# Decoder block in Bass: reordered group loop, potentials in token layout, and a last stage with VectorE's shift and a buffer per group

**Profile.** The page is one execution under the profiler, slowest core; times in us unless marked ns, Lnnn a source line. Parts: engine busy times, 40 slices in busy tenths (PEclk is TensorE's granted clock), DMA queues, the critical chain, the costliest instruction groups (busy, mean ns, idle before and its releaser), DMA issues.

```text
span 839.2 us, 20345 instructions
## 1 busy us (share of the span) xinstructions
PE 667.1 (79%) x6207; PEld 483.2 (58%) x6207; DVE 547.5 (65%) x1768; ACT 400.7 (48%) x860; POOL 346.7 (41%) x503
## 2 busy tenths in 40 slices
PE   5325788988988888989899899899892799999930
PEld 1212454754664665574575485485472799989930
DVE  3594557766765875874965865865876366656644
ACT  2001144546536536537436537445542477767726
POOL 2534056065155246245344425425416154544435
PEclk9555989999999999999999999999997799999975
DMA  7600000000000000000000000000023222222144
GB/s 250 217 0 14 0 21 21 2 8 26 6 0 29 10 0 26 13 0 23 16 0 19 19 0 19 19 0 19 19 100 78 63 63 73 67 66 65 56 169 151
DMA packets 32108, 36.68 MB, mean 44 GB/s; under 512 B 9690, under 2 KB 24987, under 8 KB 31808
## 3 DMA queue, kind: packets, MB, share of 16 engines
q1 hardware_dynamic: 23872, 23.09, 9.0%
q0 software_dynamic: 4608, 9.59, 3.4%
q10 hardware_dynamic: 3584, 3.48, 1.2%
HBM read 23.35 MB, written 12.76 MB: 43 GB/s over the span
## 4 chain that ended last, share of the span: by engine, by line
PE 50%; DVE 22%; issue 11%; POOL 7%; ACT 3%; DMA 3%; DVEq 2%; SPq 0%; POOLq 0%; ACTq 0%
PE bank L1465 13%; PE bank L1748 6%; PE bank L1758 5%; PE bank L1505 4%; DVE negmax L1140 3%; POOL rstd L728 3%; PE bank L1626 3%; PE bank L1553 2%; PE bank L1561 2%; PE bank L1595 2%; DVE xn L1025 2%; DVE stats L1016 2%; PE bank L1613 2%; PE bank L1634 2%; DVE x L1129 2%
## 5 line engine op out<-in xcount | busy, mean ns | idle before, releaser
L725 POOL TENSOR_SCALAR vare<-mv 128x1 f32<-128x1 f32 (+1 forms) x113 | 24.6, 218 | 287.5 <-DVE mv L1021 287.5
L642 ACT ACTIVATE hT<-bank,qT 128x128 f32<-128x128 f32 x288 | 82.1, 368 | 54.1 <-PE bank L1748 54.1
L829 POOL DMA_INDIRECT expert_out<-xa,v_sb x72 | 70.9, 985 | 87.4 <-DVE xa L1347 60.4
L1748 PE MATMUL bank<-xnT,qT 128*128 128x128 f32 x576 | 81.9, 286 | 2.3 <-DVE qT L1333 1.5
L770 POOL DMA_INDIRECT expert_in<-xb_rows,slot_u x72 | 72.5, 1007 | 21.2 <-issue 17.4
L1140 DVE TENSOR_REDUCE negmax<-bank 128x4 f32<-128x512 f32 x128 | 79.3, 681 | 2.7 <-PE bank L1595 2.7
L533 ACT ACTIVATE mix<-bank 128x512 f32<-128x512 f32 x128 | 66.1, 603 | 28.7 <-PE bank L1613 27.9
L1758 PE MATMUL bank<-w_t,hT 128*128 x576 | 76.9, 277 | 0.6 <-DVE xa L1340 0.5
L1748 PEld LDWEIGHTS bank<-xnT,qT 128*128 128x128 f32 x576 | 71.5, 195 | 8.2 <-DVE qT L1333 2.9
L728 POOL TENSOR_TENSOR rstd<-vare,minus_half 128x1 f32<-128x1 f32 (+1 forms) x113 | 70.5, 624 | 10.1 <-POOL vare L725 1.6
L1465 PE MATMUL bank<-xqT,w_qkv 128*128 128x512 f32 x144 | 72.3, 627 | 0.8 <-DVE kT L1053 0.8
(11 more groups left out here) (290 smaller groups left out, 1454.4 us busy)
## 6 DMA issues: line engine op xcount, KB each, us to landing
v_sb<-expert_in SPq DMA_DIRECT2D x72, 66.0 KB
ctxT<-in_ctxT SPq DMA_DIRECT2D x9, 256.0 KB, 2.9
w_t<-in_w_t ACTq DMA_DIRECT2D x1, 2064.0 KB, 8.2
xT_all<-in_xT SPq DMA_DIRECT2D x4, 512.0 KB, 5.6
x_all<-in_x SPq DMA_DIRECT2D x4, 512.0 KB, 9.0
w_t<-in_w_t SPq DMA_DIRECT2D x1, 2048.0 KB, 7.5
mix<-expert_out SPq DMA_DIRECT2D x4, 512.0 KB, 5.0
x_all<-expert_out SPq DMA_DIRECT2D x4, 512.0 KB, 8.2
```

The source lines that it names most:

```text
L642: ins = nc.scalar.activation(hx[j % 2][:, c, :], bank[2 + j % 2][:, c * P:(c + 1) * P], ACT.Gelu, bias=w1c[j % 2][:, FF + c:FF + c + 1])
L829: nc.gpsimd.indirect_dma_start(ys[:, :], bass.IndirectOffsetOnAxis(ap=tag[j % ROWS][:, HOME - P:HOME - P + 1].bitcast(U32), axis=0), ysb[j ...
L1748: ins = mm(bank[2 + j % 2][:, c * P:(c + 1) * P], w1c[j % 2][:, c * P:(c + 1) * P], xtT[j % 2], start=True, stop=True)
```

**Old kernel.**

| | before |
|---|---|
| time, median of 3 | 839.81 us |
| profiled execution | 841.11 us, span 839.2 us |
| PE (TensorE matmul) busy | 667.1 us, 79% |
| DVE (VectorE) busy | 547.5 us, 65% |
| ACT (ScalarE) busy | 400.7 us, 48% |
| POOL (GpSimd) busy | 346.7 us, 41% |
| mean granted clock of TensorE | 0.916 of full speed |

**Computes.**

```python
def first_sublayer(x):                       # L0_attn
    xn1 = layernorm(x, ln1_g, ln1_b)
    pot = xn1 @ w_pot + b_pot                # two "potentials" a token
    V, gamma = pot[..., 0], softplus(pot[..., 1]) + GAMMA_FLOOR
    # diagonal of the inverse of a tridiagonal matrix, by continued
    # fractions along the sequence, forward and backward: a_i = d_i - 1/a_{i-1}
    bk_features = bk_core_diag(V, gamma)
    x = x + bk_features @ w_bk + b_bk
    q, k, v = split_heads(layernorm(x, ln2_g, ln2_b) @ w_qkv + b_qkv)   # 8 heads of 64
    # W_t = exp(-gamma_t * DT) * W_{t-1} + ETA * outer(k_t, v_t); out_t = q_t @ W_t
    x = x + hebbian_scan(q, k, v, gamma) @ w_out + b_out
    return x + gelu(layernorm(x, ln3_g, ln3_b) @ w_ff1 + b_ff1) @ w_ff2 + b_ff2

x = _layernorm(x + first_sublayer(x))
x = _layernorm(x + cross_attention(x, ctx_1024, mask))   # 16 heads of 8, softmax
# mixture of 8 experts (128 -> 512 -> 128), the best 2 of them for each token
x = _layernorm(x + experts(x, Wr, W1, b1, W2, b2))
```

**Modification.** Potentials: each 128-token block of xT is now the stationary side of a matmul with two columns, so that the potentials come out with tokens on partitions, without copies, a trip through DMA and a transpose. The loads of x and xT alternate, and the small constants go by ScalarE's queue. Statistics and their power are done by quarters. `fill` are matmuls whose result nobody reads. Ahead of the groups, PSUM banks are handed out in turn, the decay matmul comes before the transposes, and the second group's first sums and norm come earlier. In the loop the order of the work changes on all engines, and the list of banks with it. The last stage has a buffer for each group, normalised in place and stored from there; GpSimd does two operations a group instead of four, VectorE computes the shift, and the first load and the last normalisation are split in halves.

In the diff, renamings (`BANK[...]` to `bank_of(g, ...)`) and declarations are left out.

```diff
-AHEAD = (["xh2T", "decay"] + [f"{n}{p}" for p in range(PAIRS) for n in ("q", "k")]
+AHEAD = (["decay", "xh2T"] + [f"{n}{p}" for p in range(PAIRS) for n in ("q", "k")]
...
-NTH_FIRST = {name: sum(BANK[m] == BANK[name] for m in AHEAD[:n]) for n, name in enumerate(AHEAD)}
-FIRST = [sum(BANK[m] == n for m in AHEAD) for n in range(NB)]
+BANK_FIRST = {name: n % NB for n, name in enumerate(AHEAD)}
+BANK_FIRST.update((name, BANK[name]) for name in ("kf", "cv", "xh3T"))
+NTH_FIRST = {name: sum(BANK_FIRST[m] == BANK_FIRST[name] for m in AHEAD[:n]) for n, name in enumerate(AHEAD)}
+
+
+def bank_of(g, name):
+    return (BANK_FIRST if g is None else BANK)[name]
+
+
+FIRST = [sum(BANK_FIRST[m] == n for m in AHEAD) for n in range(NB)]
...
-        acc = [x1, x1b, xbk, cumg]
+        acc = [x1, x1b, xbk, cumg, x2, xheb, xn, decay]
...
+            [sb(f"{name}{m}", [P, T] + dims) for m in range(G)]
...
-        out_tiles = [x2, xb]
...
         def _(sp):
-            for dst, src in PRE_LOADS:
-                sp.dma_start(dst, src).then_inc(pre_loaded, 16)
             for q in range(4):
                 part = slice(q * 2 * GT, (q + 1) * 2 * GT)
-                sp.dma_start(xT_all[:, part], A["xT"][:, part]).then_inc(xT_loaded[q], 16)
-            for q in range(4):
                 sp.dma_start(x_all[:, 8 * q:8 * q + 8, :],
                              A["x"][:, 8 * q:8 * q + 8, :]).then_inc(x_loaded[q], 16)
+                sp.dma_start(xT_all[:, part], A["xT"][:, part]).then_inc(xT_loaded[q], 16)
             for dst, src in LOADS:
...
+            def rows_back(g, first, last):
+                return sp.dma_start(two_rows[g][:, first:last, :, :].rearrange("p t k n -> p t (k n)"),
+                                    both[:, g * T + first:g * T + last, :])
+
+            rows_back(0, 0, 2).then_inc(y_back_part, 16)
+            rows_back(0, 2, T).then_inc(y_back[0], 16)
+            for g in range(1, G):
+                rows_back(g, 0, T).then_inc(y_back[g], 16)
...
                 sp.sem_inc(sp_held, 1)
-                sp.dma_start(A["out"][:, g * T:g * T + T, :], out_tiles[g % 2][:, :, :]).then_inc(stored[g % 2], 16)
+                if g + 1 == G:
+                    sp.wait_ge(rest_out, 1)
+                sp.dma_start(A["out"][:, g * T:g * T + T, :], acc[g][:, :, :]).then_inc(stored[g % 2], 16)
             for n in range(2):
...
-            for n in range(G):
-                act.wait_ge(zrow_mm, n + 1)
-                nc.scalar.activation(zpot_row[:, n * GT:(n + 1) * GT], bank[n % 2][0:2, :],
-                                     ACT.Copy).then_inc(zrow_copied, 1)
-
-            act.wait_ge(zrow_copied, G)
-            for n in range(2):
-                act.dma_start(zpot_seq[SEQS * n:SEQS * n + SEQS, :],
-                              zpot_row[n:n + 1, :].rearrange("a (s p) -> a s p", p=P)
-                              ).then_inc(zseq_loaded, 16)
-            act.wait_ge(zseq_loaded, 32)
-            for dst, src in EXPERT_LOADS:
-                act.dma_start(dst, src).then_inc(experts_loaded, 16)
-
+            for dst, src in PRE_LOADS:
+                act.dma_start(dst, src).then_inc(pre_loaded, 16)
             act.wait_ge(z_ready, 1)
             nc.scalar.activation(zabs[:, :], zpot[:, 1, :], ACT.Abs).then_inc(abs_done, 1)
             act.wait_ge(abs_done, 1)
             nc.scalar.activation(zln[:, :], zabs[:, :], ACT.Exp, scale=-1.0).then_inc(exp_done, 1)
             act.wait_ge(exp_done, 1)
             nc.scalar.activation(zabs[:, :], zln[:, :], ACT.Ln, bias=1.0).then_inc(zln_ready, 1)
+            act.wait_ge(weights_loaded, 16 * len(LOADS))
+            for dst, src in EXPERT_LOADS:
+                act.dma_start(dst, src).then_inc(experts_loaded, 16)
             act.wait_ge(bias_ready, 4)
...
-            turned_and_decay(None)
+            act.wait_ge(green_ready, 1)
+            drain(None, "decay", decay[:, :, :].rearrange("p t n -> p (t n)"), ACT.Exp, scale=-DT)
+            drain(None, "xh2T", xqT[:, :])
...
                 drain(g, "xaT", xnT[:, :])
                 keys(g, 0)
                 queries(g, 1)
+                queries_high(g)
                 keys(g, 1)
-                queries_high(g)
                 queries(g, 2)
-                keys(g, 2)
                 placed_queries(g, 0)
                 placed_queries(g, 2)
                 queries(g, 3)
...
                 heb_copy(g, 3)
                 drain(g, "xbT", xnT[:, :])
+                nc.scalar.activation(act_warm[:, :], minus_half[:, 0:1], ACT.Gelu_apprx_tanh)
                 act.wait_ge(xn_ready[LNB], ln_nth(g, T - 1) + 1)
                 nc.scalar.activation(xb_rows[1][:, :, 0:P], xb[:, :, :], ACT.Copy).then_inc(xb_copied, 1)
                 act.wait_ge(below_ready, g + 1)
                 nc.scalar.activation(ratio[:, :], below[:, :], ACT.Exp).then_inc(ratio_ready, 1)
+                drain(g, "xh3T", xnT[:, :])
                 keys_high(g)
                 context_values(g)
-                drain(g, "xh3T", xnT[:, :])
 
...
-                act.wait_ge(rstdc_ready, g + 1)
-                if g >= 2:
-                    act.wait_ge(stored[g % 2], 16 * (g // 2))
-                for t in range(T):
-                    ins = nc.scalar.activation(out_tiles[g % 2][:, t, :], acc[g % 4][:, t, :], ACT.Identity,
-                                               scale=rstdc[g % 4][:, t:t + 1], bias=shiftc[g % 4][:, t:t + 1])
+                act.wait_ge(shiftc_ready, g + 1)
+                for t in range(T if g + 1 < G else T // 2):
+                    ins = nc.scalar.activation(acc[g][:, t, :], acc[g][:, t, :], ACT.Identity,
+                                               scale=rstdc[g][:, t:t + 1], bias=shiftc[g][:, t:t + 1])
                 ins.then_inc(outc_ready, 1)
...
-            pool.wait_ge(mv1_ready, 1)
-            nc.gpsimd.tensor_scalar(rstd1[:, :], mv1[:, :, 1], EPS, None, ALU.add).then_inc(vare1_ready, 1)
-            pool.wait_ge(vare1_ready, 1)
-            nc.gpsimd.tensor_tensor(rstd1[:, :], rstd1[:, :], minus_half[:, :], ALU.pow
-                                    ).then_inc(rstd1_ready, 1)
+            for q in range(4):
+                part = slice(8 * q, 8 * q + 8)
+                pool.wait_ge(mv1_ready, q + 1)
+                nc.gpsimd.tensor_scalar(rstd1[:, part], mv1[:, part, 1], EPS, None, ALU.add).then_inc(vare1_ready, 1)
+                pool.wait_ge(vare1_ready, q + 1)
+                nc.gpsimd.tensor_tensor(rstd1[:, part], rstd1[:, part], minus_half[:, part], ALU.pow
+                                        ).then_inc(rstd1_ready, 1)
...
-            pool.wait_ge(green_ready, 1)
             for q in range(4):
                 pool.wait_ge(x_loaded[q], 16)
+            pool.wait_ge(gamma_ready, 1)
...
             first_sum_in(0)
             gammas(0)
+            pool.wait_ge(green_ready, 1)
             masks(0)
             for t in range(T):
                 ln_scale(LN2, 0, t)
+            pool.wait_ge(xn_ready[LN2], T)
             heb_residual(0, True)
+            first_sum_in(1)
             ff_residual(0)
-            first_sum_in(1)
+            ln_scale(LN2, 1, 0, T)
             for t in range(T):
                 ln_scale(LN3, 0, t)
+            pool.wait_ge(xn_ready[LN3], T)
             group_sum(0)
-            ln_scale(LN2, 1, 0, T)
-            heb_residual(1)
 
             with pool.Fori(0, G) as g:
+                first_sum_in(g + 2)
+                row_out(0)
+                heb_residual(g + 1)
                 gammas(g + 1)
-                row_out(0)
-                first_sum_in(g + 2)
                 ln_scale(LNA, g, 0)
                 ln_scale(LNA, g, 1)
                 ln_scale(LNA, g, 2)
                 ln_scale(LNA, g, 3)
-                ln_scale(LN2, g + 2, 0, T)
-                row_out(1)
                 pool.wait_ge(xn_ready[LNA], ln_nth(g, T - 1) + 1)
                 nc.gpsimd.tensor_tensor(
                     xab[:, :, :], xa[:, :, :],
                     bo_bc[:, :].unsqueeze(1).broadcast_to([P, T, P]), ALU.add).then_inc(xab_ready, 1)
+                ln_scale(LN2, g + 2, 0, T)
+                row_out(1)
                 row_out(2)
                 filled(pool, g, f"ks{XC - 1}")
                 masks(g + 1)
...
-                heb_residual(g + 2)
+                pool.wait_ge(chosen_ready, g + 1)
...
-                m = g % 4
                 pool.wait_ge(mvc_ready, g * T + T)
                 pool.sem_inc(pool_held, 1)
-                nc.gpsimd.tensor_scalar(varec[m][:, :], mvc[m][:, :, 1], EPS, None, ALU.add
+                nc.gpsimd.tensor_scalar(varec[g][:, :], mvc[g][:, :, 1], EPS, None, ALU.add
                                         ).then_inc(varc_ready, 1)
-                pool.wait_ge(varc_ready, g * 3 + 1)
-                nc.gpsimd.tensor_tensor(rstdc[m][:, :], varec[m][:, :], minus_half[:, 0:T], ALU.pow
-                                        ).then_inc(varc_ready, 1)
```

(183 more changed lines are left out.)

111 lines of the change are left out of this document (46 added, 65 removed), and 6 rows, old and new, of the table JOBS.

**Predicted.** Potentials were taken to bound the start, TensorE, about 88% busy, the groups, and GpSimd's cadence the last stage. The sum was 840 - 6 (to scan) - 10 (behind it) - 9 (groups) - 3 (last stage) = 812 us, range 797 to 828.

**After the run.** The kernel now needs 5.1% less time.

The changed kernel takes 796.93 us (median of 4 runs, 796.33 to 797.26), beside 839.88 us for the kernel before on the same chip: ratio 0.9488, 95% interval [0.9472, 0.9505].

The account below looks back on a forecast made before the run.

Parts of the forecast that it names:

- a reorder can only buy its waits: Eight group iterations of about 65 us: TensorE busy about 88%, so reordering gains only its waits, 9 us in all.
- The two waits that the sum named: Group loop: TensorE's two largest waits, 12.8 and 7.0 us in all, which the new order was to fill.
- the way to slower: Each group's start: without fillers TensorE's clock falls, and power chains delay groups 4 us each; about 850 us, slower chance 0.06.
- The routing reorder is held back: Routing in the groups: TensorE's rank matmul still waits for the choice before the next group starts; no separate size given.
- power chains held up behind more work of its own: Groups: power chains behind more GpSimd work hold each group up by 4 us, part of the about 850 us case.
- The scan begins at about 23 us: Ahead of the groups: DMA and copies go, power runs by quarters behind loads lasting until about 19 us; 6 us gained.
- Some 10 us between the scan and the groups: Behind the scan: 1.27 us sum and 1.71 us decay matmul leave the path, fillers hold clock, second group's sums come earlier.
- About 3 us in the last stage: Last normalisation: GpSimd's 2.14 us a group loses two operations, VectorE needs about 2 us; gain mostly from halved last group.

**Why the prediction was right in direction and wrong in size.**

The main cause is the order in the group loop, not the stretch ahead of it: the first seven iterations gave 32.4 of the 44.0 us, and each of the iterations 2 to 7 became 4.0 us shorter (389.3 to 365.2 us in six). The largest single part that was isolated is VectorE's norm for the group after next, which no longer stands between the placed queries and the maxima of the attention scores: two versions of the changed kernel, both with GpSimd's order undone, that differ in that alone took 817.2 and 788.4 us, 28.8 us apart. Of this about 18 us are direct: iterations in which TensorE's granted clock stayed at 1.00 took 62.0 against 59.8 us, which makes 18 us for eight groups. About 9 us are the low clock that the norm's wait brought into three iterations (66.6, 63.9 and 64.1 instead of 62.0). The remaining 2 us were not located.

- **TensorE is busy for about 88% of the loop, so that a reorder can only buy its waits, 9 us for eight groups.** This is the step that failed: it took the busy time as fixed. The waits fell by about what was forecast, from 7.2 to 6.2 us an iteration, some 8 us for eight groups. But the busy time fell as well, from 57.5 to 54.7 us an iteration, some 22 us for eight. Most of that is work at the low clock: the granted clock was 0.97 in the iterations before and is 1.00 after, the feed-forward matmuls' median fell from 662 to 592 ns, and in the kernel before, the four pairs of these matmuls took 5.4 us in six of the eight groups and 3.7 in the others. One such stretch costs 1.7 us: with the norm moved alone in the kernel before, iterations with it took 64.3 us, TensorE busy for 57.5, and those without 62.6, busy for 55.8. The other 1.0 us are the six spinning matmuls ahead of a transpose, whose result nobody reads and which the changed kernel leaves out: with them put back TensorE is busy for 55.7 us an iteration, though the iteration is only 0.3 us longer. The two waits that the sum named did fall, from 12.8 to 4.3 and from 7.0 to 4.5 us in all, but a new one of 12.4 us came in just ahead of the first; with GpSimd's order undone it is 4.2 us.
- **The Trainium skill, "TensorE: Matmul & The Clock Gate", section "HAM oscillation — how this bites in real kernels",** says that waits inside a loop can send TensorE's clock back to half again and again, and that the loop is to be arranged so that it stays at the full one. The trace agrees in that with the norm put back the granted clock was 0.50 from 133.6 to 147.3 us, after 6.0 us in which TensorE had been busy for 4.05. The section's example is one long wait for DMA in each pass of the loop; in the loop of the kernel with the norm put back no single wait of TensorE was longer than 1.8 us.
- **Without the spinning matmuls TensorE falls to the low clock at each group's start, the way to slower.** It did not: the granted clock is 1.00 from 84.5 to 590 us. With the spins put back the kernel took 800.3 us, 3.4 more.
- **The routing reorder is held back, because the rank matmul of the routing still waits for the choice of experts.** Half right. With the last norm before the feed-forward part put back behind the choice the kernel took 803.1 us, 6.2 more: iterations longer by 0.5 to 0.6 us, and one with the low clock. TensorE's wait for that norm grew by 5.4 us in all, and the rank matmul's wait for the choice hid 2.5 us of it.
- **GpSimd's new order was priced only as a risk, power chains held up behind more work of its own.** It did cost time, but in another way: its sum of the attention's input and bias now runs beside VectorE's first sums, four operations of which take 2.15 us instead of 1.14. With GpSimd's order alone undone the kernel took 788.4 us, 8.5 less. The Trainium skill, "SBUF — State Buffer", section "Who interferes with whom", says that a VectorE instruction with two SBUF inputs contends with a GpSimd instruction that reads SBUF; the trace agrees, with these numbers.
- **The scan begins at about 23 us, 6 us gained.** It began at 37.4, 4.4 us later. The forecast took the potentials to hide behind the loads. They cost 3.21 us of matmuls and 1.1 us of fillers a quarter, 17 us in sequence, at a granted clock of 0.50 that the fillers did not raise (16 to 33 us), and they began only at 16 us, because the small constants landed at 14.1 us behind the bulk loads. With the constants first the scan began at 33.3 us, as before the change, and the kernel took 795.6 us, 1.3 less: most of the 4.1 us was lost again in the scan, where eight small operations of VectorE took 4.8 us beside a 4.2 us operation of GpSimd, instead of 0.8.
- **Some 10 us between the scan and the groups** came out at 10.7 us, and 4.3 us more in the first iteration than in the later ones, since TensorE no longer waits there for the second group's first norm; its placing of the keys begins 3.6 us after its first matmul instead of 7.8. The parts were right only in part. The 1.27 us sum and the 1.71 us decay matmul are off the path: from the scan's last result to the q, k and v matmuls it takes 8.5 us instead of 12.5, although a 2.38 us load of a mask now stands there. But about 3 us came from the first group's Hebbian part, 12.8 us from the end of these matmuls to its first residual instead of 16.0, which the sum had not named. That the total is near 10 is partly luck.
- **About 3 us in the last stage** was too much; it gave 0.5. VectorE got its first half group 2.9 us after the last result landed, instead of 3.9, but it could begin the second group, for whose rows it waited, only 7.5 us after it instead of 5.9. The pace is then VectorE's, about 2.1 us a group, as it had been GpSimd's.

The parts do not add up by themselves. The same norm moved alone in the kernel before gave 7.1 us, together with the last norm before the feed-forward part 13.2 us, and with the spinning matmuls left out as well 13.2 us again (827.7 against 841.0). There the low clock stayed in half or more of the iterations. In the changed kernel any one of the two norms put back costs more than it gave alone or as much. What of TensorE's own order, the list of banks and the keys that VectorE took over from ScalarE makes the difference was not taken apart and stays open: iterations at a granted clock of 1.00 are 62.2 us without these and 60.9 with them, in spite of GpSimd's sum, which costs 1.0.

**What to carry to other kernels.**

A busy share does not bound what a reorder can win where the granted clock of the loop is below 1.00, or where some of the busy time is matmuls whose result nobody reads: look at the longest and the median time of one kind of matmul, and price a wait with the low clock that follows it. Look for small operations of another engine that stand between an operand and its use though nobody needs them soon, and move them to where that engine is idle; then look at what they now run beside. When work is moved behind loads, price it with the count of its weight loads and not its columns, and look at when the smallest load that it needs lands.

**What the runs showed of the hardware.**

- Two columns are not cheap: the potentials of all tokens took 9.23 us in 16 passes of 512 columns in the kernel before and take 12.8 us (four times 3.21) in 64 passes of two columns now, 0.2 us a pass, with the weight loads busy in all of the 17 us. The granted clock is 0.50 now and was 1.00 then by the profile, so that not all of the difference is the shape's.
- A load of a few KB that was issued from another queue at 4.2 us, beside 4 MB of bulk loads, took 9.87 us to land.
- The low clock moved when the order did. In the kernel before it stood in six of eight groups at the feed-forward matmuls and in two at the max scores, with the norm moved alone about evenly at both; only the changed order, with or without the spins and GpSimd's part of it, was rid of it.
- Operations of VectorE took longer beside those of GpSimd: four sums 2.15 us beside a sum and 1.14 without it, eight small products 4.8 us beside the scaling of a weight and 0.8 without it.
- The activation that was to warm ScalarE's table ahead of the routing only added loads: 36 table loads of 1.28 us each instead of 20, since the next activation used another table. None of them ended TensorE's waits.
